# Spreading the weight sums between the projections' tiles, and interleaving the chunks of gated linear attention

**Trace summary.** How to read it: one execution, slowest core, us unless ns; L and a number is a source line. 1 busy time by engine, 2 the same in 40 slices (tenths; PEclk the granted TensorE clock), 3 DMA queues, 4 the chain that set the end, 5 groups by cost and what they waited for, 6 DMA issues and landing times.

```text
span 7821.3 us, 64527 instructions; the slowest of 8 cores (7755.8 to 7821.3 us)
## 1 busy us (share of the span) xinstructions
PE 4782.9 (61%) x20619; PEld 2119.0 (27%) x21006; DVE 2835.1 (36%) x4784; ACT 940.2 (12%) x1051; POOL 511.8 (7%) x592
## 2 busy tenths in 40 slices
PE   3442588767883333336400699999999916674849
PEld 1130233323331111112100244444444402232324
DVE  0035211001112454523433566666666542222311
ACT  0013122222225222200100000000000000000000
POOL 1100000000000000000000000000000001111111
PEclk6656789888995555568755799999999958787979
DMA  8933576456643222143223455555555435666655
GB/s 117 135 114 129 149 191 181 113 142 200 182 156 98 72 62 70 44 115 107 76 71 78 119 140 140 144 141 137 145 139 142 111 127 175 185 198 167 210 164 159
DMA packets 884578, 1044.65 MB, mean 134 GB/s; under 512 B 564722, under 2 KB 744963, under 8 KB 859667
## 3 DMA queue, kind: packets, MB, share of 16 engines
q0 software_dynamic: 179408, 436.36, 25.4%
q1 hardware_dynamic: 691012, 402.80, 18.5%
q10 hardware_dynamic: 13824, 201.33, 6.9%
HBM read 881.08 MB, written 209.72 MB: 139 GB/s over the span
## 4 chain that ended last, share of the span: by engine, by line
PE 31%; DMA 25%; DVE 23%; issue 7%; SPq 6%; ACT 3%; another core or an unknown queue 3%; DVEq 1%; ACTq 0%; POOLq 0%; POOL 0%
PE ps L492 13%; DMA wf<-wuT 7%; PE ps L1437 7%; SPq L98 6%; DMA wf<-wgT 5%; DMA wmbuf<-wmod 4%; PE ps L933 3%; DVE tf32c L1242 3%; DMA wsb<-wuT 2%; DVE i32c L1245 2%; DMA gut<-sp_gu 2%; PE ps L1267 2%; DVE i32g L1350 1%; PE ps L1276 1%
## 5 line engine op out<-in xcount | busy, mean ns | idle before, releaser
L1267 PE MATMUL ps<-wqgbf,h2qfm 128*128 128x512 bf16 x4014 | 953.4, 389 | 598.3 <-DVE wqubf L1247 593.5
L1437 PE MATMUL ps<-guqf,wdb 128*128 128x512 bf16 x4014 | 923.9, 390 | 445.7 <-DMA guqf<-sp_guq 354.3
L1276 PE MATMUL ps<-wqubf,h2qfm 128*128 128x512 bf16 x4014 | 919.9, 379 | 4.3
L492 PE MATMUL ps<-h_all,wbuf 128*128 128x512 bf16 x3010 | 688.6, 390 | 289.2 <-ACT stg L501 116.9
L1267 PEld LDWEIGHTS ps<-wqgbf,h2qfm 128*128 128x128 bf16 x4096 | 408.0, 100 | 1107.2 <-issue 647.5
L1437 PEld LDWEIGHTS ps<-guqf,wdb 128*128 128x128 bf16 x4096 | 407.7, 100 | 962.9 <-issue 511.8
L1276 PEld LDWEIGHTS ps<-wqubf,h2qfm 128*128 128x128 bf16 x4096 | 400.7, 98 | 483.3
L492 PE MATMUL ps<-wbuf,h_all 128*128 128x512 bf16 x2007 | 462.8, 392 | 107.9 <-DVE stg L508 105.2
L1112 ACT ACTIVATE wsb<-wsb 128x4096 f32<-128x4096 f32 x96 | 347.2, 3617 | 1175.4 <-DVE wsum L1119 654.5
L492 PEld LDWEIGHTS ps<-h_all,wbuf 128*128 128x128 bf16 x3072 | 306.4, 100 | 672.0 <-issue 328.6
L508 DVE TENSOR_SCALAR stg<-ps 128x512 bf16<-128x512 f32 x256 | 177.0, 691 | 707.2 <-PE ps L492 697.0
(11 more groups left out here) (185 smaller groups left out, 3820.5 us busy)
## 6 DMA issues: line engine op xcount, KB each, us to landing
wdb<-sp_wqd POOLq DMA_DIRECT2D x64, 2048.0 KB, 12.9
wsb<-wgT ACTq DMA_DIRECT2D x32, 2048.0 KB, 9.3
wsb<-wuT ACTq DMA_DIRECT2D x32, 2048.0 KB, 9.5
wsb<-wdT ACTq DMA_DIRECT2D x32, 2048.0 KB, 9.4
wf<-wgT POOLq DMA_DIRECT2D x64, 1024.0 KB, 9.0
wf<-wuT POOLq DMA_DIRECT2D x64, 1024.0 KB, 9.0
wdf<-wdT POOLq DMA_DIRECT2D x64, 1024.0 KB, 10.5
wmbuf<-wmod POOLq DMA_DIRECT2D x48, 1024.0 KB, 11.3
```

What stands on the lines that cost most here:

```text
L492: d("tensor", lambda e, lhsT=lhsT, rhs=rhs, k=k, bank=bank: e.matmul(ps[bank][:, 0:512], lhsT, rhs, start=(k == 0), stop=(k == ND - 1)), " ...
L1267: d("tensor", lambda e, k=k, tt=tt, gbank=gbank, icsl=icsl: e.matmul(ps[gbank][:, 0:512], h2qfm[:, k * T + 128 * tt:k * T + 128 * (tt + 1) ...
L1276: d("tensor", lambda e, k=k, tt=tt, ubank=ubank, icsl=icsl: e.matmul(ps[ubank][:, 0:512], h2qfm[:, k * T + 128 * tt:k * T + 128 * (tt + 1) ...
L1437: d("tensor", lambda e, ic=ic, msl=msl, bank=bank: e.matmul(ps[bank][:, 0:512], wdb[:, msl * NIC * 128 + 128 * ic:msl * NIC * 128 + 128 * ...
```

**Old kernel.**

| | before |
|---|---|
| time, median of 2 runs | 7994.19 us (7964.95 to 8023.44) |
| profiled execution: its time, and its span on the slowest core | 7822.85 us, 7821.3 us |
| busy share of the span: PE, DVE, ACT, POOL | 61%, 36%, 12%, 7% |
| chain that ended last, by engine | PE 31%, DMA 25%, DVE 23%, issue 7% |
| from 960 to 2340 us (`p2`): PE busy, granted clock, DMA rate | 1062.27 of 1380 us, 0.88, 166 GB/s |
| from 2450 to 3330 us (`p3`): PE, DVE busy, granted clock, DMA rate | 273.27 and 435.68 of 880 us, 0.50, 69 GB/s |

**Computes.**

```python
def step(S, inp):                      # attention, chunk by chunk
    Q, K, V, G = inp                   # G: cumulative sum of log gates
    qg = Q * scale * jnp.exp(G)
    o_inter = jnp.einsum('bhck,bhkv->bhcv', qg, S)
    A = jnp.where(tril, jnp.einsum('bhck,bhsk->bhcs', Qh, Kh), 0.0)
    o_intra = jnp.einsum('bhcs,bhsv->bhcv', A, V)
    S = S * jnp.exp(gl)[..., None] + jnp.einsum('bhck,bhcv->bhkv', Kw, V)
    return (S, o_inter + o_intra)
...
scale = jnp.mean(jnp.abs(w)) + EPS     # _quant_weight: one scale per weight
wq = jnp.clip(jnp.round(w / scale), -1.0, 1.0)
...
h = _layernorm(x, axis=-1) * (1 + ca) + sa
x = x + ga * _L0_attn_ref(h, ...)
h = _layernorm(x, axis=-1) * (1 + cb) + sb
x = x + gb * _L0_ffn_ref(h, ...)
```

**Patch.** In `p2` one tick follows every fourth output tile, where four followed every 16. A tick's sum moves from ScalarE to VectorE; ScalarE keeps the issue of the load.

```diff
                             kb.guard_set(("stg", sslot), *vout)
+                        if (it % 4) == 3:
+                            kb.tick5w(1)
                     kb.guard_set(("wbuf", quarter % 2), "T", kb.cnt["T"])
-                    kb.tick5w(4)
...
-                    kb.dwait("scalar", vw)
-                    kb.guard_wait("scalar", ("acc", sl))
-                    va = d("scalar", lambda e, sl=sl: e.activation(
-                        wsb[:, sl * 4096:(sl + 1) * 4096],
-                        wsb[:, sl * 4096:(sl + 1) * 4096],
-                        AF.Abs, bias=0.0, scale=1.0,
-                        accum_out=acc[:, sl:sl + 1]), "A")
-                    kb.guard_set(("wsb", sl), "A", va)
-                    kb.wait("vector", "A", va)
+                    kb.dwait("vector", vw)
+                    kb.guard_wait("vector", ("acc", sl))
+                    va = d("vector", lambda e, sl=sl: e.tensor_reduce(
+                        acc[:, sl:sl + 1], wsb[:, sl * 4096:(sl + 1) * 4096],
+                        AX.X, OP.add, apply_absolute_value=True), "V")
+                    kb.guard_set(("wsb", sl), "V", va)
```

```diff
+            def front_U(cc):
+                sl = cc % 2
+                kb.dwait("tensor", LD[cc]["sp"])
                 for j4 in range(4):
-                    bank = j4 % 2
-                    kb.guard_wait("tensor", ("bank", bank))
+                    kb.guard_wait("tensor", ("bank", 5))
...
+                    kb.guard_set(("bank", 5), "V", vv)
...
+            def front_T(cc):
...
-                for hh in range(HN):
-                    vext = d("vector", lambda e, sl=sl, hh=hh: e.tensor_copy(
-                        ecols_b[:, sl * HN + hh:sl * HN + hh + 1],
-                        epos_b[:, sl * D + 128 * hh + 127:sl * D + 128 * hh + 128]),
-                        "V" if hh == HN - 1 else None)
+                d("vector", lambda e, sl=sl: e.tensor_copy(
+                    ecols_b[:, sl * HN:(sl + 1) * HN],
+                    hap(epos_b, sl * D + 127, [[2 * D, 128], [128, HN]])), "V")
...
+            def pass2_group(cc, hg):
...
+                if cc > 0:
+                    d("vector", lambda e, hg=hg: e.tensor_tensor(
+                        s_tmp[:, :], ps[4][:, 0:512],
+                        s_f32[:, 512 * hg:512 * (hg + 1)], OP.add), "V")
...
+                vcast = d("gpsimd", lambda e, hg=hg: e.tensor_copy(
+                    s_bf[:, 512 * hg:512 * (hg + 1)],
+                    s_f32[:, 512 * hg:512 * (hg + 1)]), "G")
...
+                if hg == 3:
+                    vT_end = kb.cnt["T"]
+                    kb.guard_set(("vbuf", sl), "T", vT_end)
...
+            load_gseg(0)
+            loads(0)
+            front_U(0)
+            front_T(0)
+            front_gates(0)
+            for cc in range(p3_chunks):
+                nxt = cc + 1
+                if nxt < p3_chunks:
+                    loads(nxt)
+                pass2_group(cc, 0)
+                if nxt < p3_chunks:
+                    front_U(nxt)
+                pass2_group(cc, 1)
+                if nxt < p3_chunks:
+                    front_T(nxt)
+                pass2_group(cc, 2)
+                if nxt < p3_chunks:
+                    front_gates(nxt)
+                pass2_group(cc, 3)
                 if cc % 4 == 3:
...
+                    tail(cc)
+                if nxt < p3_chunks and nxt % 4 == 0:
+                    load_gseg(nxt // 4)
```

More of the change, by code:

```diff
@@ L607, in p3 @@
             qg_b = E3(nc.sbuf_tensor("qg_b", [128, 2 * D], BF16))
-            s_tmp = E3(nc.sbuf_tensor("s_tmp", [128, 128], F32))
+            s_tmp = E3(nc.sbuf_tensor("s_tmp", [128, 512], F32))
             kh_b = E3(nc.sbuf_tensor("kh_b", [128, 2 * D], BF16))
@@ L622, in p3, with loads @@
             CH_STRIDE = ND * 128 * 128
-            for cc in range(p3_chunks):
+            LD = {}
+            FR = {}
+            def loads(cc):
                 sl = cc % 2
-                seg = cc // 4
                 kb.guard_wait("sync", ("qbuf", sl))
@@ L643, in p3, with load_gseg @@
                               hap(sp_sp, (128 * cc) * D, [[D, 128], [1, D]]), f"sp{sl}")
[L644 to L655, removed]
+                LD[cc] = dict(q=v_q, k=v_k, v=v_v, kt=v_kt, sp=v_sp)
+            def load_gseg(seg):
+                kb.guard_wait("sync", ("gseg",))
+                for hh2 in range(HN):
+                    v_g = kb.dma("sync",
+                                 g_seg[:, 512 * hh2:512 * (hh2 + 1)]
+                                 .rearrange("p (c t) -> p c t", t=128),
+                                 hap(sp_g, (4 * seg) * CH_STRIDE + hh2 * (128 * 128),
+                                     [[128, 128], [CH_STRIDE, 4], [1, 128]]),
+                                 "gseg")
+                kb.guards[("gseg_ld", seg)] = [v_g]
+            def front_U(cc):
+                sl = cc % 2
+                kb.dwait("tensor", LD[cc]["sp"])
                 for j4 in range(4):
-                    bank = j4 % 2
-                    kb.guard_wait("tensor", ("bank", bank))
-                    vT = d("tensor", lambda e, sl=sl, j4=j4, bank=bank: e.matmul(
-                        ps[bank][:, 0:512], U_bf[:, :],
+                    kb.guard_wait("tensor", ("bank", 5))
+                    vT = d("tensor", lambda e, sl=sl, j4=j4: e.matmul(
+                        ps[5][:, 0:512], U_bf[:, :],
                         spc[:, sl * D + 512 * j4:sl * D + 512 * (j4 + 1)],
@@ L663, in p3 @@
                     kb.wait("scalar", "T", vT)
-                    kb.guard_wait("scalar", ("entm", sl))
-                    va = d("scalar", lambda e, sl=sl, j4=j4, bank=bank: e.activation(
+                    if j4 == 0:
+                        kb.guard_wait("scalar", ("entm", sl))
+                    va = d("scalar", lambda e, sl=sl, j4=j4: e.activation(
                         en_tm[:, sl * D + 512 * j4:sl * D + 512 * (j4 + 1)],
-                        ps[bank][:, 0:512], AF.Exp, bias=0.0, scale=1.0 / GLN), "A")
+                        ps[5][:, 0:512], AF.Exp, bias=0.0, scale=1.0 / GLN), "A")
                     kb.wait("vector", "A", va)
-                    kb.guard_wait("vector", ("spcum", sl))
-                    vv = d("vector", lambda e, sl=sl, j4=j4, bank=bank: e.tensor_scalar(
+                    if j4 == 0:
+                        kb.guard_wait("vector", ("spcum", sl))
+                    vv = d("vector", lambda e, sl=sl, j4=j4: e.tensor_scalar(
                         spcum[:, sl * D + 512 * j4:sl * D + 512 * (j4 + 1)],
[L672 to L678, removed]
+                        ps[5][:, 0:512], 1.0, None, OP.mult), "V")
+                    kb.guard_set(("bank", 5), "V", vv)
+                kb.guard_set(("spbuf", sl), "T", kb.cnt["T"])
+                FR[cc] = dict(spcum=kb.cnt["V"], entm=kb.cnt["A"])
+            def front_T(cc):
+                sl = cc % 2
+                kb.dwait("vector", LD[cc]["kt"])
+                kb.wait("vector", "A", FR[cc]["entm"])
                 kb.guard_wait("vector", ("ktall", sl))
@@ L682, in p3 @@
                     en_tm[:, sl * D:(sl + 1) * D], OP.mult), "V")
+                FR[cc]["ktall"] = v_ktall
+                kb.guard_set(("entm", sl), "V", v_ktall)
+                kb.guard_set(("ktbuf", sl), "V", v_ktall)
+                vtr = None
                 for g in range(2):
                     pb = psb[g]
-                    kb.wait("tensor", "V", v_spcum)
+                    kb.wait("tensor", "V", FR[cc]["spcum"])
                     kb.guard_wait("tensor", ("psb", g))
@@ L704, in p3, with front_gates @@
                     kb.guard_set(("psb", g), "A", vexp)
-                kb.wait("vector", "A", kb.cnt["A"])
+                kb.guard_set(("spcum", sl), "T", vtr)
+                FR[cc]["exps"] = kb.cnt["A"]
+                kb.wait("vector", "A", FR[cc]["exps"])
                 kb.guard_wait("vector", ("ecols", sl))
-                for hh in range(HN):
-                    vext = d("vector", lambda e, sl=sl, hh=hh: e.tensor_copy(
-                        ecols_b[:, sl * HN + hh:sl * HN + hh + 1],
-                        epos_b[:, sl * D + 128 * hh + 127:sl * D + 128 * hh + 128]),
-                        "V" if hh == HN - 1 else None)
-                kb.dwait("vector", v_q)
-                kb.dwait("vector", v_k)
+                d("vector", lambda e, sl=sl: e.tensor_copy(
+                    ecols_b[:, sl * HN:(sl + 1) * HN],
+                    hap(epos_b, sl * D + 127, [[2 * D, 128], [128, HN]])), "V")
+            def front_gates(cc):
+                sl = cc % 2
+                kb.dwait("vector", LD[cc]["q"])
+                kb.dwait("vector", LD[cc]["k"])
+                kb.wait("vector", "A", FR[cc]["exps"])
                 kb.guard_wait("vector", ("qgall", sl))
@@ L722, in p3 @@
                     eneg_b[:, sl * D:(sl + 1) * D], OP.mult), "V")
[L723 to L730, removed]
```

(194 more changed lines are left out.)

77 lines of the change are left out of this document (removed).

**Forecast.** It took TensorE's waits behind evictions to bound the projections and the chain of waits the chunks; -290, +30 and -40 us gave -300 from 7994, so 7690, lowered to 7660 as the profiled run took 7823; range 7490 to 7790.

**After the run.** The kernel now needs 3.8% less time.

The kernel after takes 0.9623 of the time before (95% interval 0.9606 to 0.9639): 7526.9 us against 7824.3 us, 297 us less.

The account below looks back on a forecast made before the run.

Parts of the forecast that it names:

- The idle time behind evictions nearly vanishes, -290 us: Projections: spreading the weight sums removes nearly all of the 310.5 us of idle TensorE before two projection groups, -290 us.
- A reduction of 4096 columns takes 4.4 us and fits between evictions: Projections: VectorE's sum of 4096 columns takes 4.4 us, with an eviction under the 6.9 us that two banks allow.
- ScalarE only issues loads, two ahead: Projections: ScalarE only issues the weight loads, two ahead, while VectorE reduces; part of the -290 us.
- The gate projection's waits come from ScalarE's program order: Projections: 116.9 us of TensorE's idle time stands behind ScalarE's evictions; the prediction counted it within the 310.5 us.
- The first layernorm gets 30 us slower: First layernorm: VectorE takes on 16 reductions, about 70 us, in part where it waits today, +30 us.
- The chunks save 5 us each, less what late loads cost, -40 us: Attention chunks: edits save about 5 us per chunk, 75 in all, less one cumulative-sum bank and late loads, -40 us.
- Crowded transfers hold the projections back: Projections: crowded transfers leave them unimproved; with late loads of 20 us in 16 chunks, near 8200 us; slower: 0.02.

**Why the prediction was right.**

It forecast 300 us less, and the kernel got 297 us faster (7824.3 to 7526.9 us). The time that it gave, 7660 us, came out 133 us too high, though inside its range of 7490 to 7790: it counted from 7994 us and only in part from the 7823 us of the profiled execution, and 7823 less 300 would have been 7523. The main cause is in the projections: TensorE's waits behind evictions fell from 304 to 42 us, and it took both halves of the edit to the weight sums. The projections fell by 303 us, from 1459.5 to 1156.6 us, while the layernorm's loss of 44 us and the chunks' gain of 52 us nearly cancel. Four ways of placing the same 2 MB sums, by the time of the projections:

| projections, us | sum on ScalarE | sum on VectorE |
|---|---|---|
| four sums in a bunch per weight quarter | 1459.5 (before) | 1527.9 |
| one sum per four output tiles | 1287.7 | 1156.6 (after) |

Spreading alone gains 172 us, moving alone loses 68, and both together gain 303. That the sum is met within 3 us is in part luck: the terms below are off by up to 33 us each, and the errors cancel.

- **The idle time behind evictions nearly vanishes, -290 us.** Right. The waits of TensorE behind VectorE's evictions fell from 187 to 39 us and behind ScalarE's from 117 to 4 us, on the slowest cores. That is 261 us, with 33 of the 42 that are left behind late stores; matmuls that run faster add 33 us (688.6 + 462.8 = 1151.4 us busy before, 672.9 + 445.1 = 1118.0 after). The prediction did not count that second part. It comes from the clock: the median matmul takes 379 ns in both, and from the busy time and the granted clock, stretch by stretch, I estimate that TensorE lost about 50 us to the half clock before and 15 after. Before, the granted clock was 0.66 in the 6 us that followed a wait of 11.63 us and 1.00 in the 42 us after those, so the full 2.4 GHz came back only some time after such a stop. Over the projections the granted clock rose from 0.88 to 0.98.

Busy time by stretch before, behind one bunch (granted clock is the third number from the end):

```profile
1352.00:1358.00 6.00, 5.82 (x19) 2.29 (x20) 0.75 (x3) 0.32 (x1) 0.00 (x0) 0.66 1.05 333
1358.00:1400.00 42.00, 41.79 (x192) 19.07 (x195) 8.86 (x13) 7.10 (x4) 0.00 (x0) 1.00 0.50 150
```

- **A reduction of 4096 columns takes 4.4 us and fits between evictions.** Right: it takes 4.42 us, and 4.4 had been worked out from 0.686 us for 512 columns and 2.286 us for 2048. Two output banks of 3.45 us each give TensorE 6.9 us; from the start of one eviction over reduction and addition to the end of the next it takes 6.3 us. The Trainium skill says in "VectorE: DVE Perf Modes", section "The perf-mode tier table (the rule you actually need)", that a tensor_reduce has only the slowest mode, and the section "Rules for kernel authors" asks to consider restructuring one on a hot path. The trace agrees on the rate (2.286 us for 2048 bf16 columns and 4.42 us for 4096 f32 columns, 1.1 ns a column in both types). Here it needed no restructuring: on ScalarE the sum takes 3.62 us, and the move to the slower engine still paid, because it stands in a gap of VectorE's program, and the sum and the wait for its load no longer stand ahead of ScalarE's evictions.

- **ScalarE only issues loads, two ahead.** Right when ticks are spread, except in the gate projection: there ScalarE issues each load between its own evictions, and VectorE waits for all 16, 159.6 us in all. That costs next to nothing, as VectorE evicts nothing there; only the last of these waits holds TensorE, for 9.34 us. The move is a gain only with spread ticks: with the sum on VectorE and the ticks in a bunch, two of four loads came too late, VectorE idled 8.49 us for one of them, and TensorE waited 20.9 us per quarter behind VectorE's evictions, where it had waited 11.7 (187 / 16) before the change; the projections took 1527.9 us.

- **The gate projection's waits come from ScalarE's program order.** The prediction had only the 116.9 us of them. With the ticks spread and the sum left on ScalarE, 96.9 us remained, 7.70 us of load and 3.62 us of sum ahead of each held eviction; with the sum on VectorE too, 3.7 us. The Trainium skill states in "PSUM — Partial Sum Buffer", section "Engine vs sequencer instructions", that ScalarE's and VectorE's queues are strictly first in, first out; the run shows what that costs, since TensorE had stood still for 6.14 us, both tiles done, when the eviction let it go on. More than half of the hold is the 7.70 us for a load that is issued only then. The sum of 3.62 us and two evictions of 0.60 us would by themselves take about 5 of the 6.9 us that two banks allow, by my estimate. So it is not shown that the sum had to leave ScalarE: keeping it there and issuing its load a tick earlier was not run.

- **The first layernorm gets 30 us slower.** The right direction, too small: 44 us (350.7 to 395.0). With the sums back on ScalarE it took 349.2 us, so the moved sum is the whole of it. VectorE has 70.7 us of reductions there and waits 30.1 us for their loads, about 101 us, where it waited 58.2 us for ScalarE's sums. The ticks still stand in bunches of four in this stage.

VectorE's group in the layernorm after, 515 to 915 us:

```profile
L1155 DVE TENSOR_REDUCE acc<-wsb 128x1 f32<-128x4096 f32 x16 | 70.7, 4420 | 30.9 <-DMA wsb<-wgT 30.1
```

- **The chunks save 5 us each, less what late loads cost, -40 us.** Right, somewhat low: 52 us by the two traces, and with the attention stage of before put back alone the chunks took 928.1 us again, against 874.9. About 8 us of that are lost again ahead of the first chunk, whose loads now stand behind 16 loads of g. A chunk fell from 40.0 to between 35 and 36.5 us. The loads do come late: after each normalization the next front waits 18.7 to 18.8 us, and 2 or 3 us in some other chunks. The prediction charged about 35 us for this and overlooked that the kernel before waited there as well, 14.6 to 15.0 us at each of the three places, so the new order costs 4 us more at each. Which of the chunk edits (overlap, one wide add, one column copy) brings how much was not separated.

- **Crowded transfers hold the projections back.** Together with late loads of 20 us in every chunk, this was the strongest way to a slower time, and it did not come. The rate rose from 166 to 212 GB/s and stores landed late enough to hold evictions for 82 us, but two banks hid 49 of them from TensorE.

**What to carry to other kernels.**

Work that an engine does on the side costs what it delays in that engine's program, so place it in pieces that fit between two evictions (here 4.42 us in a window of 6.9 us), with its load issued early enough that no eviction stands behind the wait for it. Judge placement and engine together: of two edits that gain 303 us as a pair, one alone gained 172 us and the other alone lost 68 us. A stop of TensorE costs more than its length, so read the matmuls' busy time as well as the idle time in front of them.

**What the runs showed of the hardware.**

The transfer engines had room: with 2 MB loads spread evenly the core moved 212 GB/s over 1125 us of projections at a DMA share of 0.79, against 166 GB/s at 0.58 before, while all 8 cores ran the same program. A load of 2 MB took hardly longer, 9.7 to 10.3 us to landing in the median against 9.3 to 9.5 before. The small stores of 128 KB took longer: 6.7 to 8.2 us to landing in the median, against 2.0 to 3.0 before.

The full clock is not back at once when TensorE starts again: granted 0.66 in the first 6 us after a wait of 11.63 us, 1.00 in the 42 us after those. In all, the matmuls of the projections took 33 us less with the same work.
